# An attention and expert layer: the second routed rows added in SBUF by an accumulating DMA

**Profile.** One profiled execution on the slowest core, in us unless ns is written; L12 is line 12 of the kernel. 1 busy time (PEld: TensorE's weight loads), 2 busy tenths in 40 slices (PEclk: granted clock), 3 DMA queues, 4 the chain that ended last, 5 costly groups with the idle time before them and its releaser, 6 DMA issues.

```text
span 432.2 us, 7924 instructions
## 1 busy us (share of the span) xinstructions
PE 395.6 (92%) x2041; PEld 270.1 (62%) x2041; DVE 293.9 (68%) x762; ACT 204.8 (47%) x600; POOL 224.0 (52%) x299
## 2 busy tenths in 40 slices
PE   5999999999998999978878999999969999999994
PEld 2456766675665666655645767776656776766783
DVE  4399999999989999983558444555424444545496
ACT  2345665665665655434433444544424444444321
POOL 4145453478387877656356677743414333333381
PEclk8599999999999999997999999999969999999998
DMA  6970000001010000002112222221311112111393
GB/s 220 403 294 2 0 2 0 3 20 36 0 35 23 29 14 30 25 26 70 35 51 75 66 78 84 84 64 50 91 45 46 49 51 60 52 49 39 116 356 131
DMA packets 22120, 31.39 MB, mean 73 GB/s; under 512 B 4304, under 2 KB 15824, under 8 KB 21568
## 3 DMA queue, kind: packets, MB, share of 16 engines
q1 hardware_dynamic: 17184, 21.24, 15.0%
q0 software_dynamic: 4320, 9.38, 6.4%
q10 hardware_dynamic: 576, 0.27, 0.3%
HBM read 18.30 MB, written 12.57 MB: 71 GB/s over the span
## 4 chain that ended last, share of the span: by engine, by line
PE 46%; DVE 13%; issue 4%; DMA 3%; ACT 2%; SPq 1%; POOL 1%; DVEq 0%
PE bank L528 12%; PE bank L505 9%; PE bank L506 9%; PE bank L518 5%; DVE weighted L938 3%; PE bank L488 2%; PE bank L683 2%; PE bank L676 2%; PE bank L677 2%; DMA y_dram<-y,xg 1%; DVE prod L950 1%; DVE den L939 1%; PE bank L648 1%; DVE bank L954 1%; SPq L325 1%
## 5 line engine op out<-in xcount | busy, mean ns | idle before, releaser
L400 POOL DMA_INDIRECT y_dram<-y,xg x71 | 68.1, 959 | 99.3 <-DVE y L1003 99.0
L996 DVE SCALAR_TENSOR_TENSOR tanh<-tanh,bank 128x384 f32<-128x384 f32 x71 | 39.3, 554 | 97.8 <-ACT tanh L775 97.8
L772 ACT ACTIVATE nTe<-bank,columns_in 128x128 f32<-128x128 f32 x71 | 32.5, 458 | 108.3 <-PE bank L488 108.3
L385 POOL DMA_INDIRECT sorted_dram<-rows,row_to x64 | 63.3, 990 | 19.0 <-issue 16.7
L528 PE MATMUL bank<-w_dn,hidT 128*128 x426 | 65.5, 290 | 1.6 <-DVE y L1003 0.8
L528 PEld LDWEIGHTS bank<-w_dn,hidT 128*128 128x128 f32 x426 | 53.7, 193 | 10.9 <-issue 9.6
L444 POOL TENSOR_TENSOR weighted<-weighted 128x512 f32<-128x512 f32 x32 | 40.5, 1266 | 37.6 <-DVE weighted L938 37.3
L505 PE MATMUL bank<-w_gu,nTe 128*128 x142 | 59.2, 499 | 0.0
L506 PE MATMUL bank<-w_gu,nTe 128*128 x142 | 58.4, 493 | 0.0
L648 PEld LDWEIGHTS bank<-weighted,ident 128*128 128x128 f32 x256 | 34.0, 196 | 17.2 <-issue 12.9
L938 DVE TENSOR_TENSOR weighted<-bank,kv 128x1024 f32<-128x1024 f32 x32 | 38.9, 1214 | 3.1 <-ACT bank L767 3.1
(11 more groups left out here) (170 smaller groups left out, 710.5 us busy)
## 6 DMA issues: line engine op xcount, KB each, us to landing
xg<-sorted_dram SPq DMA_DIRECT2D x71, 65.0 KB, 1.9
w_gu<-in_w_gu SPq DMA_DIRECT2D x1, 3072.0 KB, 17.6
c_all<-y_dram SPq DMA_DIRECT2D x8, 256.0 KB, 5.2
rows<-y_dram SPq DMA_DIRECT2D x8, 256.0 KB, 5.9
out<-x_all SPq DMA_DIRECT2D x8, 256.0 KB, 2.5
w_dn<-in_w_dn SPq DMA_DIRECT2D x1, 1536.0 KB, 20.8
x_all<-in_x SPq DMA_DIRECT2D x1, 1280.0 KB, 8.7
c_all<-in_ctx SPq DMA_DIRECT2D x1, 1280.0 KB, 11.2
```

What stands on the lines that cost most here:

```text
L385: pool.indirect_dma_start(sorted_dram, IndirectOffsetOnAxis(row_to[:, b, k:k + 1], 0), rows[:, b, k, :], None).then_inc(rows_out[part_of(b ...
L400: pool.indirect_dma_start(y_dram, IndirectOffsetOnAxis(xg[slot][:, ID:ID + 1].bitcast(INT32), 0), y[slot][:, :], None)\
L996: dve.scalar_tensor_tensor(tanh[n % 2][:, :], tanh[n % 2][:, :], 1.0, gu_ps[n % 2][1][:, 0:F], ALU.add, ALU.mult).then_inc(gated, 1)
```

**Starting point.**

- median of 3 runs: 433.8 us
- the profiled execution's own time: 433.98 us
- its span: 432.2 us
- PE busy: 395.6 us (92%)
- DVE busy: 293.9 us (68%)
- POOL busy: 224.0 us (52%)
- ACT busy: 204.8 us (47%)
- granted TensorE clock, mean: 0.964

**Reference program.**

```python
x = x + tanh(g_xattn) * attention(layernorm(x), ctx_1024)
normed = layernorm(x) * gamma + beta
top_v, top_i = top_k(softmax(normed @ router_w.T), 2)
gates = softmax(top_v)
out = sum over the two chosen experts e of gates[e] * swiglu(normed, gate_up_w[e], down_w[e])
out = out + swiglu(normed, shared_gate_up_w, shared_down_w)
x = x + tanh(g_ffn) * out
```

**Patch.** The second choices are no longer loaded into a tile of their own. GpSimd waits for the first choices of a quad and issues on its own queue a DMA that adds the second choices to them in SBUF. Its sixteen additions are left out, and VectorE waits for the quad's DMA, with a semaphore for each quad.

```diff
-        yf = [c_all, rows[:, :, :, :].rearrange("l b k w -> l (b k w)")[:, 0:B * D]]
+        yf = c_all
...
-        y_summed = sem("y_summed")
+        y_summed = [sem(f"y_summed{i}") for i in range(B // QUAD)]
...
-                for k in range(TOP_K):
-                    sp.dma_start(yf[k][:, part], y_rows[k][:, part]).then_inc(yf_in[q], 16)
+                sp.dma_start(yf[:, part], y_rows[0][:, part]).then_inc(yf_in[q], 16)
...
-            for h in range(B // 2):
-                if h % (QUAD // 2) == 0:
-                    pool.wait_ge(yf_in[h // (QUAD // 2)], 16 * TOP_K)
-                part = col(2 * h, 2)
-                pool.tensor_tensor(yf[0][:, part], yf[0][:, part], yf[1][:, part], ALU.add).then_inc(y_summed, 1)
+            for q in range(B // QUAD):
+                part = col(q * QUAD, QUAD)
+                pool.wait_ge(yf_in[q], 16)
+                pool.dma_start(yf[:, part], y_rows[1][:, part], accum_op=ALU.add).then_inc(y_summed[q], 16)
...
-                    dve.wait_ge(y_summed, m + 1)
+                    dve.wait_ge(y_summed[2 * m // QUAD], 16)
                     dve.wait_ge(base_done, m + 1)
-                    dve.tensor_tensor(x_all[:, part], x_all[:, part], yf[0][:, part], ALU.add).then_inc(out_done, 1)
+                    dve.tensor_tensor(x_all[:, part], x_all[:, part], yf[:, part], ALU.add).then_inc(out_done, 1)
```

**Forecast.** TensorE was taken to set the pace where the change acts; 1.4 us back from GpSimd's additions and 1.4 us lost to one stall at VectorE's fifth half left 433.8 us, range 431.4 to 438.5.

**Outcome.** Slower: a run takes 1.5% more time than it did.

The kernel after takes 440.67 us (median of 6 runs, 438.88 to 441.71), the one before 433.39 us (6 runs). The ratio is 1.0148, 95% interval 1.0098 to 1.0198: 1.5% slower. The ratios in this document leave out the executions that ran disturbed, so they need not be the quotients of the medians.

A forecast was written before the change was run, and what follows sets the result against it.

The forecast's parts named there:

- the issue of 0.96 us: GpSimd's issue of the first quad's adding transfer: 0.96 us, counted before a 2.2 us landing, giving the sum at about 412.5.
- way to slower: At the kernel's end: adding transfers follow each other only every 3.2 us, giving 440 us; slower by over 1%: 0.23.

**Why the prediction was wrong.**

**Where the loss comes from.** The kernel became 1.5% slower (ratio 1.0148, interval 1.0098 to 1.0198) because the first adding transfer lands 7.8 us after its issue, 5.4 us after VectorE wants its sum. TensorE stood idle for 4.9 us behind VectorE, ran at half its clock after that, which cost another 2.8, and won 1.4 back: 6.3 us, the difference of the two traces. With the first use alone moved four halves later, and every transfer as it is, the kernel took 432.74 us, a ratio of 0.9985 (0.9942 to 1.0028) to the kernel before.

**What was right.** The forecast said that GpSimd's additions slow VectorE's and cost 1.4 us, which would come back. They did: the pair of down products that stood 0.69 us in the chain of waits stands there 0.44 once the clock is back. It said that the first quad would land at about 409.3 and be the place of the wait. GpSimd issued at 409.78, and the wait is there, on the first quad and on no other.

**The step that failed.** The forecast took the landing of a scatter of 64 KB on idle DMA engines, 2.2 us, "or later", for an adding transfer of 256 KB, put the sum at 412.5 us, and took 1.4 us for the wait. It came at 417.6, and VectorE waited 5.42 us. The sum even held the issue of 0.96 us twice, since the 2.2 us already run from the start of the issue; without that it would have been a microsecond shorter still. The forecast did name full queues, but only as something that would slow the train of eight sums in its way to slower. It didn't ask which queue is served first. All eight plain loads were issued by 410.3 us; up to 414.4 the records have packets of their queue alone, although three adding transfers were issued by then. Two runs show that this order, and not the adding, delays the first sum. With the same transfers as plain copies the first still landed 7.4 us after its issue, and VectorE waited 5.16 us. With plain loads let only three quads ahead, the engines had run empty before the adding transfer's first packet, and it landed after 4.4 us. So of the 7.8 us about 3.4 are the queue; the other 4.4 are the transfer itself, twice the 2.2 that were read for it.

The Trainium skill's page "DMA: Bandwidth & Descriptors", section "Queues, rings and completion order", says that each DMA engine takes turns, packet by packet, between the queues that have work. The trace here doesn't show that: between 410.5 and 414.4 us there are 591 packets of SyncE's queue and none of GpSimd's, and 452 of them come after 411.5, when the 1.7 us that a first packet took with empty engines were over. The measurement decides; why the queues didn't alternate before 414.4 stays open.

**The term that was missing.** A stall was priced as its own length. But TensorE stood 4.88 us behind VectorE, and its granted clock then fell from 1.00 to 0.50, which made seven steps last 6.12 us. With ten products of no use put into that gap the clock stayed at 1.00, the same steps took 3.31 us, and the kernel 437.26 us in place of 440.67, with VectorE's wait unchanged. So the wait cost 4.9 us and its echo 2.8, against 1.4 forecast for both.

The Trainium skill's page "TensorE: Matmul & The Clock Gate", section "What's actually happening", says that the throttled clock is the default state and activity releases it. The trace agrees: 0.50 behind the idle stretch, 1.00 behind the filled one.

**The way to slower.** It was given as adding transfers that follow each other too slowly, with the loss at the end of the kernel, for a time of 440 us. The time is near the measured one by luck, for the mechanism is another: the loss lies at the first sum. The eight sums landed from 417.6 to 427.5 us, one every 1.4 us in place of 3.2, and no later quad waited for one. What stays open is how much the adding itself adds to the 440.67 us. With plain copies in its place the kernel took 436.45 us, 4.2 less, but from the first plain load to the end the two traces differ by 1.3 us only.

**What to carry to other kernels.**

Before work is moved from an engine to a transfer behind a queue of others, ask what the DMA engines have been given already: here the first sum came at 417.6 us, when the last plain load had just landed (417.1), not one load and one landing later. Find the first use and give it that much distance; moving one constant by four halves was worth 4.3 us between two traces of this stage here, and 7.9 between the medians. And price a stall of TensorE with its clock: 4.9 us of idle time cost 7.7.

**What the runs showed of the hardware.**

- With plain loads of SyncE's queue outstanding, the first packet of GpSimd's queue came 4.7 us after its transfer was issued where it adds, and 4.0 us after where it only copies (1 packet against 686 of the other queue in 4.3 us). Where the plain loads had run out, it came after 1.7 us.
- Adding transfers move fewer bytes: nearly alone on the engines they carried 1.00 MB in 5 us, 200 GB/s, with the engines full. Plain copies, most of them on the same queue, went at 393 GB/s in the comparable stretch (1.34 MB in 3.4 us). What makes the difference is not shown.
- GpSimd takes 0.95 us to issue an adding transfer of 256 KB (three in 2.84 us) and 0.62 to issue a plain one (three in 1.87 us).
